# Per-graph statistics buffers, vectors spread by broadcasting DMAs and a new instruction order in a two-layer graph attention kernel on eight cores

## What was changed

Row minima, row sums, reciprocals, norm statistics, moments and inverse deviations get an axis for the graph, and the waits that guarded their reuse go. Vectors are loaded already spread, by DMAs that read one row into all 128 partitions; `turn_b`, the three `spread_b`, `keep_late` and the three `keep_b` go. The order of all engines and the PSUM banks are new; some steps change engine: `o_hi 1` (VectorE) and `o_hi 2` (ScalarE) go to GpSimd, `residual` of graph 0 goes from VectorE to GpSimd, and `second_half` of graph 3 goes to VectorE while graph 1's goes to GpSimd. The DMA path for the heads' rows (`BY_DMA`) is empty before and after, and its code for TensorE rows is taken out. `MERGE_ORDER` is as it was, h1 first.

```diff
-    "turn_b": (11,),
-    "spread_b 0": (15,),
-    "spread_b 1": (52,),
-    "spread_b 2": (67,),
...
 SCALAR
-    "x1_keep": (150, 157, 170, None),
-    "exps last": (160, 171, 177, 182),
-    "turn_hi last": (169, 174, 180, None),
+    "x1_keep": (145, 152, 166, None),
+    "exps last": (156, 164, 172, 177),
+    "turn_hi last": (165, 167, 175, None),
...
 VECTOR
-    "norm_x1 m0": (None, None, None, 234),
-    "mask_and_min last": (206, 215, 235, 244),
-    "norm_x1 m1": (None, None, None, 236),
-    "last_result": (237, 241, 245, None),
+    "norm_x1 m0": (None, None, None, 233),
+    "last_result": (234, 239, 245, None),
+    "norm_x1 m1": (None, None, None, 235),
+    "mask_and_min last": (205, 216, 236, 240),
...
 GPSIMD
-    "split_lo h1": (13, 17, None, None),
-    "o_lo 0": (14,),
-    "o_lo 3": (15,),
-    "split_lo h2": (16, None, None, None),
+    "o_lo 0": (10,),
+    "split_lo h0": (11, 20, None, None),
+    "o_hi 1": (12,),
+    "o_hi 3": (13,),
+    "o_lo 2": (14,),
+    "o_lo 1": (15,),
+    "o_lo 3": (16,),
+    "split_lo h1": (17, 19, None, None),
...
-        ln_stats = {n: sb(f"stats_{n}", [P, M, 6]) for n in LNS}
+        ln_stats = {n: sb(f"stats_{n}", [P, NB, M, 6]) for n in LNS}
...
-        row_sum = {n: sb(f"row_sum_{n}", [P, M]) for n in NAMES}
+        row_sum = {n: sb(f"row_sum_{n}", [P, NB, M]) for n in NAMES}
...
+            def spread_late(name, vector, done):
+                load(late_vector(name), vector.to_broadcast([P, LATE[name]]), done)
+
+            spread_late("a_out", a_out.rearrange("(a d) -> a d", a=1), loaded_a_out)
             for dst, w in ((Wu[:], w1), (Wd[:], w2), (Wl[:, :, 0:O1], W_last)):
                 load(dst, w.rearrange("(k p) o -> p k o", p=P), loaded_ffn)
+            spread_late("a_last", a_last.rearrange("s o a -> a (s o)"), loaded_late)
+            for name, vector in (("gamma", gamma), ("beta", beta)):
+                spread_late(name, vector.rearrange("(a d) -> a d", a=1), loaded_late)
+            for dst, vector in ((b1_col, b1), (b2_col, b2)):
+                sp.dma_start(dst[:], vector.rearrange("(k p) -> p k", p=P), allow_slow_non_contiguous=True).then_inc(loaded_late, 16)
...
             def exps(g, n):
 
-                if g > 0:
-                    act.wait_ge(*inverted.whole(f"invert {n}", g - 1))
                 for m in range(M):
                     act.wait_ge(*masked.half(f"mask_and_min {n}", g, m))
...
             def invert(g, n, m=None):
 
-                if g > 0:
-                    for reached in result_left.all("last_result", g - 1) if n == "last" else scaled.all(f"scale {n}", g - 1):
-                        dve.wait_ge(*reached)
                 at = slice(0, M) if m is None else slice(m, m + 1)
```

More of the change, by code:

```diff
@@ L80 @@
[L80 to L98, removed]
+    "whole 1 0": (11,),
+    "fcol": (12, None, None, None),
+    "turn_x": (None, 13, 31, 56),
+    "row h0": (14, 32, 49, 69),
+    "row h2": (15, 26, 55, 77),
+    "row h1": (16, 27, 52, 70),
@@ new lines @@
+    "whole 0 0": (17,),
+    "values 2": (None, 18, 41, 59),
+    "row h3": (19, 33, 50, 81),
+    "values 5": (None, 20, 37, 64),
+    "values 3": (None, 21, 46, 65),
+    "values 1": (None, 22, 40, 76),
+    "values 4": (None, 23, 42, 58),
+    "turn h0": (24, 47, 71, 92),
+    "values 0": (None, 25, 43, 61),
+    "turn h2": (28, 53, 62, 83),
+    "turn h1": (29, 39, 63, 88),
+    "attend h0": (30, 51, 73, 94),
+    "turn h3": (34, 44, 75, 95),
+    "attend h2": (35, 60, 66, 90),
+    "attend h1": (36, 45, 68, 96),
@@ new lines @@
+    "attend h3": (38, 48, 80, 98),
+    "merge 0": (54, 72, 86, 103),
+    "merge 1": (57, 79, 85, 102),
+    "row merge": (67, 84, 91, 105),
+    "turn merge": (74, 89, 99, None),
+    "attend merge": (78, 93, 101, None),
+    "ffn_up": (82, 97, 104, None),
+    "ffn_down": (87, 100, 107, None),
+    "turn_x1": (106, 112, 124, None),
+    "last_values 1": (108, 116, 127, 134),
+    "last_values 0": (109, 115, 128, 133),
+    "turn merge m0": (None, None, None, 110),
+    "row last": (111, 120, 130, 136),
@@ new lines @@
+    "attend merge m0": (None, None, None, 113),
+    "turn merge m1": (None, None, None, 114),
+    "attend merge m1": (None, None, None, 117),
+    "turn last": (118, 125, 135, None),
+    "ffn_up m0": (None, None, None, 119),
+    "ffn_up m1": (None, None, None, 121),
+    "ffn_down m0": (None, None, None, 122),
+    "ffn_down m1": (None, None, None, 123),
+    "attend last": (126, 129, 137, None),
+    "turn_x1 m0": (None, None, None, 131),
+    "turn_x1 m1": (None, None, None, 132),
+    "turn last m0": (None, None, None, 138),
@@ L99 @@
+    "turn last m1": (None, None, None, 139),
+    "attend last m0": (None, None, None, 140),
+    "attend last m1": (None, None, None, 141),
 }
 SCALAR = {
[L101 to L127, removed]
@@ L141 @@
[L141 to L153, removed]
@@ L166 @@
-    "turn_hi merge m1": (None, None, None, 159),
-    "exps last": (160, 171, 177, 182),
[L168 to L172, removed]
-    "turn_hi last": (169, 174, 180, None),
-    "x1_keep m0": (None, None, None, 176),
-    "turn_hi last m0": (None, None, None, 183),
-    "turn_hi last m1": (None, None, None, 184),
+    "w_hi 0 1": (0,),
@@ new lines @@
+    "whole_x m1": (1, None, None, None),
+    "whole_x m0": (2, None, None, None),
+    "w_hi 0 0": (3,),
+    "w_hi 1 0": (4,),
+    "w_hi 1 1": (5,),
+    "whole_keep 0 1": (6,),
+    "whole_keep 1 0": (7,),
+    "whole_keep 1 1": (8,),
+    "x_hi": (None, 9, 30, 66),
+    "scores h0": (10, 34, 57, 87),
+    "scores h1": (11, 27, 64, 109),
+    "scores h2": (12, 26, 65, 96),
+    "exps h0": (13, 39, 78, 110),
+    "value_hi 2": (None, 14, 48, 81),
+    "scores h3": (15, 32, 56, 105),
+    "exps h2": (16, 47, 68, 98),
@@ new lines @@
+    "value_hi 5": (None, 17, 41, 80),
+    "exps h1": (18, 33, 70, 112),
+    "value_hi 1": (None, 19, 44, 100),
+    "value_hi 3": (None, 20, 63, 118),
+    "exps h3": (21, 40, 72, 117),
+    "whole_keep 0 0": (22,),
+    "turn_hi h0": (23, 53, 86, 122),
+    "value_hi 0": (None, 24, 59, 76),
+    "turn_hi h2": (25, 61, 77, 113),
+    "value_hi 4": (None, 28, 46, 82),
+    "turn_hi h1": (29, 42, 79, 119),
+    "elu_exps h0": (31, 62, 93, 127),
+    "turn_hi h3": (35, 49, 95, 128),
+    "elu_exps h2": (36, 75, 90, 121),
@@ new lines @@
+    "clip h0": (37, None, None, 129),
+    "elu_exps h1": (38, 60, 85, 131),
+    "clip h2": (43, None, None, 124),
+    "scale h3": (None, 45, 91, None),
+    "scale h0": (None, 50, None, None),
+    "elu_exps h3": (51, 67, 104, 134),
+    "scale h2": (None, 52, 74, 99),
+    "clip h3": (54, None, None, None),
+    "split_hi h2": (55, 83, 103, None),
+    "split_hi h3": (58, None, None, 137),
+    "merge_keep 0": (69, 92, 115, 141),
+    "merge_keep 1": (71, 101, 116, 142),
+    "scale h1": (None, None, 73, None),
@@ new lines @@
+    "scores merge": (84, 108, 123, 144),
+    "clip h1": (None, None, 88, 132),
+    "exps merge": (89, 111, 126, 146),
+    "turn_hi merge": (94, 120, 135, None),
+    "elu_exps merge": (97, 125, 138, None),
+    "split_hi h1": (None, None, 102, 136),
+    "ffn_relu": (106, 133, 143, None),
+    "add_b2": (107, None, 140, None),
+    "scale merge": (None, 114, 130, None),
+    "clip merge": (None, None, 139, None),
+    "x1_keep": (145, 152, 166, None),
+    "scale merge m0": (None, None, None, 147),
@@ new lines @@
+    "last_keep 1": (148, 158, 168, 174),
+    "last_keep 0": (149, 159, 169, 173),
+    "turn_hi merge m0": (None, None, None, 150),
+    "scores last": (151, 162, 170, 176),
+    "elu_exps merge m0": (None, None, None, 153),
+    "turn_hi merge m1": (None, None, None, 154),
+    "clip merge m0": (None, None, None, 155),
+    "exps last": (156, 164, 172, 177),
+    "elu_exps merge m1": (None, None, None, 157),
+    "add_b2 m0": (None, None, None, 160),
+    "ffn_relu m0": (None, None, None, 161),
@@ L177 @@
+    "ffn_relu m1": (None, None, None, 163),
+    "turn_hi last": (165, 167, 175, None),
+    "x1_keep m0": (None, None, None, 171),
+    "turn_hi last m0": (None, None, None, 178),
+    "turn_hi last m1": (None, None, None, 179),
 }
 VECTOR = {
[L179 to L185, removed]
@@ L186 @@
-    "norm_x m1": (7, None, None, None),
-    "fold_heads 0 0": (8,),
-    "norm_x m0": (9, None, None, None),
+    "stats x m0": (0, None, None, None),
+    "keep_a": (1,),
+    "aggregate x m0": (2, None, None, None),
+    "stats x m1": (3, None, None, None),
+    "var_eps x m0": (4, None, None, None),
+    "aggregate x m1": (5, None, None, None),
+    "var_eps x m1": (6, None, None, None),
+    "norm_x m0": (7, None, None, None),
+    "norm_x m1": (8, None, None, None),
+    "fold_heads 0 0": (9,),
@@ L273 @@
-    "mask_and_min last": (206, 215, 235, 244),
-    "clip merge m0": (None, None, None, 208),
-    "elus merge m0": (None, None, None, 209),
-    "clip merge m1": (None, None, None, 211),
-    "elus merge m1": (None, None, None, 213),
+    "fold_heads 1 1": (12,),
```

(211 more changed lines are left out.)

340 lines of the change are left out of this document (54 added, 286 removed).

## The computation

```python
h = relu(layernorm(x))                          # x: 32 graphs x 256 nodes x 256, fp32
# layer 0: four attention heads, then a merging attention, then an FFN
def gat(x, adj, W, a):                          # per head
    Wh = x @ W
    e = (Wh @ a[:O])[:, None] + (Wh @ a[O:])[None, :]
    e = where(adj > 0, leaky_relu(e, 0.01), -1e9)
    return softmax(e) @ Wh
h4  = concat(elu(gat(h, adj, W_heads[i], a_heads[i])) for i in range(4))   # 256 x 1024
out = elu(gat(h4, adj, W_out, a_out))           # 256 x 256
y   = relu(out @ w1 + b1) @ w2 + b2 + out
x1  = x + layernorm(y) * gamma + beta
# layer 1: one attention of width 128 beside its own values
h   = relu(layernorm(x1)) @ W
x2  = x1 + concat(softmax(leaky_relu(e(h, a), 0.2) + mask) @ h, h)
```

## Where the time went without the edit

| | before |
|---|---|
| time, median of 3 (range) | 147.55 us (147.36 to 148.08) |
| profiled execution, its own time | 147.94 us |
| span of its slowest core | 146.2 us (all cores 144.1 to 146.2) |
| TensorE busy | 136.1 us, 93%, 904 products |
| VectorE busy | 118.9 us, 81% |
| ScalarE busy | 110.5 us, 76% |
| GpSimd busy | 30.2 us, 21% |
| DMA | 5.31 MB, nearly all of it in the first half and the last tenth |

### One profiled run, no edit

How to read it: one execution, slowest core, us unless ns; L and a number is a source line. 1 busy time by engine, 2 the same in 40 slices (tenths; PEclk the granted TensorE clock), 3 DMA queues, 4 the chain that set the end, 5 groups by cost and what they waited for, 6 DMA issues and landing times.

```text
span 146.2 us, 3049 instructions; the slowest of 8 cores (144.1 to 146.2 us)
## 1 busy us (share of the span) xinstructions
PE 136.1 (93%) x904; PEld 122.8 (84%) x904; DVE 118.9 (81%) x431; ACT 110.5 (76%) x301; POOL 30.2 (21%) x39
## 2 busy tenths in 40 slices
PE   5899899999998999999999999999999999938972
PEld 4863879988897999999999999999899989836742
DVE  0598999989999999799889988669988499774541
ACT  0464699999987998997599998999904899525580
POOL 1377404000784100700000000010160131140010
PEclk9999999999999999999999999999999999995598
DMA  4899700000000000000000000000000000000214
GB/s 99 223 296 272 224 10 0 0 2 2 0 4 0 0 0 4 0 2 0 4 2 0 0 4 0 0 0 2 0 4 2 0 0 0 4 0 0 101 48 140
DMA packets 3963, 5.31 MB, mean 36 GB/s; under 512 B 334, under 2 KB 2412, under 8 KB 3948
## 3 DMA queue, kind: packets, MB, share of 16 engines
q1 hardware_dynamic: 3888, 5.11, 11.9%
q10 hardware_dynamic: 60, 0.02, 0.0%
HBM read 4.08 MB, written 1.05 MB: 35 GB/s over the span
## 4 chain that ended last, share of the span: by engine, by line
PE 71%; DVE 10%; ACT 7%; issue 5%; DMA 4%; DVEq 0%; POOL 0%; SPq 0%; ACTq 0%
PE ps L1506 35%; PE ps L1581 7%; PE ps L1702 5%; PE ps L1609 5%; PE ps L1723 4%; DMA work<-in_L_gnn_W_heads 4%; DVE x L1173 3%; PE ps L1562 3%; PE ps L1746 3%; PE ps L1602 2%; ACT work L980 2%; ACT work L971 2%; PE ps L1621 1%; PE ps L1647 1%; ACT probsT_last L918 1%
## 5 line engine op out<-in xcount | busy, mean ns | idle before, releaser
L1299 DVE CUSTOM_DVE_ANT_0 work<-work,mask_first 128x256 f32<-128x256 f32 x40 | 16.7, 458 | 3.4 <-ACT work L971 3.3
L1506 PE MATMUL ps<-Wo_lo,cat_hi 128*128 128x258 f32 x64 | 18.7, 293 | 0.0
L1506 PE MATMUL ps<-Wo_hi,cat_lo 128*128 128x258 f32 x64 | 18.1, 283 | 0.0
L1506 PE MATMUL ps<-Wo_hi,cat_hi 128*128 128x258 f32 x64 | 18.0, 282 | 0.0
L1581 PE MATMUL ps<-ident,work 128*128 128x128 f32 x96 | 15.2, 281 | 2.8 <-ACT work L980 2.7
L980 ACT ACTIVATE work<-work,row_min_h 128x256 f32<-128x256 f32 x32 | 16.4, 541 | 0.0
L1581 PEld LDWEIGHTS ps<-ident,work 128*128 128x128 f32 x96 | 11.2, 143 | 4.5 <-issue 3.0
L1506 PE MATMUL ps<-probsT_lo,val_hi 128*128 128x256 f32 x48 | 14.3, 299 | 0.0
L1343 DVE SCALAR_TENSOR_TENSOR work<-work,ps 128x512 f32<-128x512 f32 (+1 forms) x21 | 13.5, 652 | 0.6 <-ACT work L1020 0.5
L971 ACT ACTIVATE work<-ps,fcol_heads 128x256 f32<-128x256 f32 x32 | 13.4, 497 | 0.2 <-PE ps L1581 0.2
L1506 PE MATMUL ps<-probsT_hi,val_lo 128*128 128x256 f32 x48 | 13.5, 281 | 0.0
(11 more groups left out here) (134 smaller groups left out, 395.5 us busy)
## 6 DMA issues: line engine op xcount, KB each, us to landing
x_in<-in_x SPq DMA_DIRECT2D x4, 256.0 KB, 8.3
work<-in_L_gnn_W_heads SPq DMA_DIRECT2D x2, 512.0 KB, 6.7
work<-in_L_gnn_W_out SPq DMA_DIRECT2D x3, 256.0 KB, 8.3
out<-x SPq DMA_DIRECT2D x3, 256.0 KB, 2.1
adj_sb<-in_adj SPq DMA_DIRECT2D x1, 256.0 KB, 8.7
x<-in_L_gnn_W_out SPq DMA_DIRECT2D x1, 256.0 KB, 10.3
Wu<-in_L_gnn_w SPq DMA_DIRECT2D x1, 256.0 KB, 9.3
Wd<-in_L_gnn_w SPq DMA_DIRECT2D x1, 256.0 KB, 9.3
```

The lines of the kernel that those rows point to most:

```text
L1299: nc.vector.tensor_tensor_reduce(probs[n][:, m, :], probs[n][:, m, :], mask[:, m, :], -1.0, 3e38, ALU.add, ALU.min, row_min[n][:, m:m + 1] ...
L1506: ins = nc.tensor.matmul(out_ap, l, r, start=first and i == 0, stop=final and i == 2)
```

## Expected

TensorE was taken to bound the middle, busy for all 34.00 us between 75 and 109 us. 147.55 - 1.2 (spreading products) - 2.0 (end) + 0.1 (GpSimd chain) = 144.45 us; predicted 144.4 us, range 142.4 to 146.6.

## Timing with the edit

Faster: a run takes 3.0% less time than it did.

| | before | after |
|---|---|---|
| time, median (range, runs) | 147.81 us (147.36 to 148.08, 4) | 143.61 us (142.89 to 159.10, 4; the others 143.43 and 143.78) |
| ratio without the 159.10 us, 95% interval | | 0.970 [0.966, 0.974] |
| profiled execution, its own time | 147.94 us | 142.89 us |
| span of the slowest core | 146.2 us (cores 144.1 to 146.2) | 141.0 us (cores 138.6 to 141.0) |
| granted clock of the cores | 0.973 to 0.988 | 0.984 to 1.000 |

The kernel is 4.2 us faster by these medians, and 4.4 us by the ratio. The profiled execution of the kernel after is the fastest of its runs, so the two profiles lie 5.0 us apart.

What follows compares the result with a forecast made beforehand.

Steps and rivals of the forecast that it cites:

- the end: Last layer: buffers by graph remove ScalarE's 2.90 us and TensorE's 2.27 us idling; counted as 2 us gained.
- the spreading products: TensorE loses ten products and one transpose, about 1.8 us; 1.2 us counted, as the first four lie in the set-up.
- the new order: At the end, puts graph 1's exponentials ahead of other work, graph 2's masking no longer between graph 3's normalising halves; no separate term.
- the deduction for the slow clock and the queued work: At the end, graph 3's transposes could begin some 3 us earlier; slow clock and graph 2's queued work eat a third.
- GpSimd's chain ahead of the first merge: Five weight steps between low parts of h0 and h1 of graph 0, ending near 47 us; 0.1 us loss.
- the added 0.6 MB of DMA: Broadcasting DMAs bring some 0.6 MB more while the queue is busy, but what uses them comes late enough.

## Looking back

### Why the prediction was right, and where its terms were off

The time fell by 4.2 us, from 147.81 to 143.61 us, where 144.4 us was forecast in a range of 142.4 to 146.6 us, 3.1 us below the 147.55 us then known. The direction and the place hold. The sum does not hold term by term: the end was taken too small, the spreading products too large, and the new order was given nothing. That it came out so near is partly luck, as the oversized term and a dip of the clock that nobody forecast made up for part of the two that were too small.

Below, the mean undisturbed core stands for the mean span of all cores with a granted clock above 0.96, and the end is the stretch from graph 3's first statistics of y to the end of the span.

**The main cause: one wait at the end.** All four graphs shared one small buffer for the row sums of the last layer, so graph 1's exponentials on ScalarE waited until VectorE had made the reciprocals of graph 0. That step stood behind most of graph 3's norms in VectorE's order, at 130.46 us. ScalarE idled 2.90 us, TensorE 2.27 us behind it, and graph 2's masking, which stood between the two halves of graph 3's normalising, held the second half until 134.27 us. The kernel before with only that one reciprocal step moved ahead of the norms took 141.8 us on the mean undisturbed core, against 145.0 us: 3.2 us of the 5.0 to 5.3 us by which such cores fell in all (from 144.9 to 145.2 us, by the executions taken, to 139.9 us). With only the buffers kept apart by graph it took 141.2 us against 144.9 us, 3.8 us less. With the one step moved, graph 2's exponentials still wait 1.1 us for graph 1's reciprocals, and the end takes 16.4 to 16.5 us; with the buffers apart it takes 15.8 to 15.9 us.

The changed kernel has both cures. Its buffers are apart, and its new order makes the reciprocals of graph 0 at 122.66 us, ahead of graph 3's statistics, while graph 1's exponentials start at 124.83 us. The prediction named the buffers as what takes the wait away, and they do so alone, in the old order. But it did not see that the new order moves the reciprocals too. So the gain at the end cannot be credited to the buffers only; the new order with shared buffers was not run. The Trainium skill says, in "Trainium Architecture — The Big Picture", section "Inside one NeuronCore", that each engine runs its own stream and they meet only through semaphores. The trace agrees, as a reciprocal of 0.13 us late in one stream held two others for over 2 us.

**The gain at the end was forecast as 2 us and is 4.0 us on the mean core, 4.6 us between the slowest cores.** The step that failed is the deduction for the slow clock and the queued work. The prediction saw that graph 3's transposes could begin 3 us earlier, and let the half clock and the queued work of graph 2 eat a third of it. They began 4.5 us earlier, at 130.61 us for 135.14 us, and nothing was eaten, as the half clock was itself what followed the wait. TensorE idled 2.3 us, and on the slowest core the granted clock was 0.5 in the next two slices: the eight products of graph 1's last attention took 2.05 us, against 1.13 us with the buffers apart. The kernel before with spare products in that wait and the wait kept had a clock of 0.999. Its end took 18.8 us, against 19.5 to 20.6 us before, and the mean undisturbed core gained 0.6 us. Without the wait the end takes 15.8 us. So the wait itself is worth 3.0 us, and the clock 0.7 to 1.8 us on top by the core, where the prediction subtracted. The Trainium skill, "TensorE: Matmul & The Clock Gate", section "What's actually happening", names 1.2 and 2.4 GHz as the two states of this gate. The trace agrees with its 2.05 and 1.13 us for the same work.

**The spreading products were forecast as 1.2 us and are 0.4 us.** With the new loading alone the mean undisturbed core took 144.5 us against 144.9 us. In the traces 0.3 us lie in the set-up, where the stretch from the folded columns' products to the first of graph 1's values fell from 4.1 to 3.8 us. From there to graph 3's first statistics it fell from 106.1 to 106.4 us to 105.7 to 105.9 us. But the buffers alone, with every spreading product in place, shortened this middle as much, to 105.8 us, and both together did not shorten it further (105.4 and 105.9 us on two cores). So how much the products cost where TensorE is full stays open.

**The new order was given nothing and is worth about 1.0 us beyond the buffers and the loading.** With buffers and loading in the old order the mean undisturbed core took 140.9 us, and the changed kernel 139.9 us. The traces put it in the middle: from the first product of graph 1's values to graph 3's first statistics it is 105.4 and 105.9 us in the old order and 104.4 to 104.8 us in the changed kernel. Which of its many moves does this was not tried.

**The set-up takes some of it back.** In the changed kernel TensorE waits there for the folded columns, and on two of the eight profiled cores the clock falls after it: on the slowest, behind a wait of 1.41 us, four products took 3.54 us, against 1.88 us at the full level. From the folded columns' products to graph 3's first statistics that core needed 110.3 us, and the six cores without a dip 108.1 to 108.6 us; the kernel before needed 110.2 to 110.5 us. That is why only 0.6 us of the gain lie ahead of the end on the slowest core. The dip is not the new order's alone, as a core with buffers and loading in the old order had it too (3.50 us for the same products). The slowest core sets the time, and in four executions of the changed kernel it was one with a clock of 0.983 to 0.988. The 13 cores of 36 below 0.99 had a mean span of 140.9 us, against 139.3 us for the others, so the dip hides part of the gain. Seven spare products in the set-up's waits left one such core of 22, but lowered the mean span by 0.2 us only; part of the cores were late for a reason that stays open.

**GpSimd's chain ahead of the first merge** was feared as a small loss. It ended at 47.63 us, near the 47 us forecast, and the merge came at 49.75 us, so it cost nothing. The forecast that the added 0.6 MB of DMA does no harm holds too, as the loading alone made nothing slower.

### What to carry to other kernels

In this kernel the waits on a buffer's reuse cost at most 0.4 us where the pipeline was full and 3 to 4 us where it drained. There, look at what ScalarE or VectorE waits for, and whether a tiny step (here 0.13 us) stands late in another engine's order. Moving that step gave 3.2 us with no more memory, and a buffer by graph gave 0.6 us more. When a change holds two cures for one wait, try each alone before crediting either. When a wait of TensorE goes, count the clock that fell behind it as part of the gain, and look at every core, since a wait elsewhere can bring the dip to some of them only.

### What the runs showed of the hardware that was not expected

The same wait does not lower the clock alike on all cores. In one execution of the kernel before, the two slices behind the wait had 0.5 on two cores, 0.7 on two, and 0.6 to 0.9 in one or two slices on the other four. With the loading alone, which keeps the wait, three cores of one execution kept the full clock throughout and three others fell behind it. In the set-up of the changed kernel, waits of 1.41 and 1.52 us were followed by a dip on two of eight cores, and a wait of 1.78 us on a third core was not.

The spare products are nearly free where they fill a wait. The stretch from graph 3's first statistics to the end took 18.75 us with eight of them in it. It took 143.9 - 125.14 = 18.76 us on a core of the kernel with only the new loading, which had the wait, no spare products and the full clock.
